# Two changes of order in a two-layer transformer kernel: where the expert rows' loads are issued, and over which steps an attention sequence's tail is dealt

### Which function is being tuned?

```python
# layer 0 attention: 16 sequences, 256 tokens, 16 heads of 8
att1 = einsum('bhtd,bhsd->bhts', q, k) * scale
att2 = einsum('bhtd,tsd->bhts', q, rk)          # rk, rv: relative embeddings
att = softmax(where(causal, att1 + att2, -inf))
y1 = einsum('bhts,bhsd->bhtd', att, v)
y2 = einsum('bhts,tsd->bhtd', att, rv)
x = x + ga * ((y1 + y2) @ Wproj + bproj)
...
# both layers: y[choice, token] is the row that the chosen expert made of the token
x = x + gb * (weight[0] * y[0] + weight[1] * y[1])
```

### Which lines change?

Expert phases: of the 16 row loads only the 4 of the first two chunks are issued inside the expert phase; the other 12 become the first work of SyncE in the phase behind it. Attention of layer 0: the tail of sequence b - 1 moved over the steps of sequence b and the first of b + 1. On TensorE it was, from j = 3 of its own sequence on: values of half 0, heads 0 and 1 | heads 2 and 3 | values of half 1 | denominators and the whole fold | projection. It is now, from j = 1 of the next sequence on: values of half 0, all heads, ahead of the transposes | values of half 1 | denominators and three quarters of the fold | in j = 0 of the sequence after that, the last quarter of the fold ahead of the transposes, and the projection. VectorE normalizes and ScalarE gates in that j = 0 too. The loops go over 69 steps in place of 68.

```diff
+        STEPS = PAIRS + NP + 1
...
-            def values(b, half, heads):
+            def values(b, half):
...
-                for h in heads:
+                for h in range(4):
...
-            def fold(b):
+            def fold(b, groups):
                 pe.wait_ge(rel_masked, NP * (b + 1))
-                for g in range(4):
+                for g in groups:
...
-                x.then_inc(y_done, 1)
+                if groups[-1] == 3:
+                    x.then_inc(y_done, 1)
...
-            for m in range(PAIRS + 4):
+            for m in range(STEPS):
                 b, j = place(m)
+                tail = 1 <= b <= B
                 if exists(m):
                     scores(m)
                 if j == 0:
-                    if exists(m - 1):
-                        turn(m - 1, 0)
-                        values(b - 1, 0, (2,))
-                        turn(m - 1, 1)
-                        values(b - 1, 0, (3,))
-                elif j == 1:
+                    if b >= 2:
+                        fold(b - 2, (3,))
                     if exists(m - 1):
                         turn(m - 1, 0)
                         turn(m - 1, 1)
-                    if b >= 1:
-                        values(b - 1, 1, (0, 1, 2, 3))
+                    if b >= 2:
+                        project(b - 2)
+                elif j == 1:
+                    if tail:
+                        values(b - 1, 0)
+                    if exists(m - 1):
+                        turn(m - 1, 0)
+                        turn(m - 1, 1)
                 elif j == 2:
                     if exists(m - 1):
                         turn(m - 1, 0)
                         turn(m - 1, 1)
-                    if b >= 1:
-                        denominators(b - 1)
-                        fold(b - 1)
+                    if tail:
+                        values(b - 1, 1)
                 else:
                     if exists(m - 1):
                         turn(m - 1, 0)
-                    if b >= 1:
-                        project(b - 1)
+                    if tail:
+                        denominators(b - 1)
                     if exists(m - 1):
                         turn(m - 1, 1)
-                        values(b, 0, (0, 1))
+                    if tail:
+                        fold(b - 1, (0, 1, 2))
                 if exists(m - 1):
                     rel_values(m - 1)
...
+                if j == 0 and b >= 2:
+                    normalize(b - 2)
                 if exists(m - 1):
                     row_sums(m - 1)
-                if j == 0 and 1 <= b:
+                if j == 0 and 1 <= b <= B:
                     invert(b - 1)
-                if b >= 1 and j == 2:
-                    normalize(b - 1)
...
                 if exists(m - 1):
                     copy(m - 1, 0)
-                if j == 3 and b >= 1:
-                    gate(b - 1)
-                if exists(m - 1):
                     copy(m - 1, 1)
                 if exists(m):
                     exp(m)
+                if j == 0 and b >= 2:
+                    gate(b - 2)
...
+LEAD = 2
+
+def choice_rows(sp, k, r, n):
+    for c in range(TOPK):
+        first = c * NT + 4 * n
+        sp.dma_start(r.got[:, c, 4 * n:4 * n + 4, :],
+                     k.y_dram.rearrange("(n p) c -> p n c", p=P)[:, first:first + 4, :]).then_inc(r.rows_in[n], 16)
...
-            for n in range(NCH):
-                for c in range(TOPK):
-                    sp.dma_start(r.got[:, c, 4 * n:4 * n + 4, :], choice_rows(c, n)).then_inc(r.rows_in[n], 16)
+            for n in range(LEAD):
+                choice_rows(sp, k, r, n)
...
+            for n in range(LEAD, NCH):
+                choice_rows(sp, k, r, n)
```

More of the change, by code:

```diff
@@ L959, in chunk, with _ @@
             return 0 <= n < NCH
+        @block.sync
+        def _(sp):
+            for n in range(LEAD, NCH):
+                choice_rows(sp, k, r, n)
         @block.gpsimd
@@ L1764, in count @@
             return j // UNROLL + 1
-        def choice_rows(choice, n):
-            first = choice * NT + 4 * n
-            return k.y_dram.rearrange("(n p) c -> p n c", p=P)[:, first:first + 4, :]
         def moved(j):
```

### Where does the old version spend its time?

The page is one execution under the profiler, slowest core; times in us unless marked ns, Lnnn a source line. Parts: engine busy times, 40 slices in busy tenths (PEclk is TensorE's granted clock), DMA queues, the critical chain, the costliest instruction groups (busy, mean ns, idle before and its releaser), DMA issues. The chain is left out here.

```text
span 1445.2 us, 42520 instructions
## 1 busy us (share of the span) xinstructions
PE 1174.2 (81%) x17496; PEld 969.8 (67%) x17496; DVE 901.3 (62%) x1898; ACT 668.4 (46%) x1380; POOL 568.5 (39%) x650
## 2 busy tenths in 40 slices
PE   6688888898889866778888588899977579999983
PEld 4466676776677755767778444555556569999982
DVE  4578877887788854810000077798975847667654
ACT  5444433443344434033443185576765036666543
POOL 4323422432243010657777300221210448888740
PEclk9999999999999975579999789899996569999996
DMA  7422222222221001044555700000003035555636
GB/s 219 148 44 42 41 39 41 41 44 40 35 43 30 4 24 51 1 136 154 155 159 167 190 15 1 1 2 1 2 3 102 0 123 180 176 178 178 193 112 176
DMA packets 111231, 118.88 MB, mean 82 GB/s; under 512 B 28192, under 2 KB 78592, under 8 KB 110528
## 3 DMA queue, kind: packets, MB, share of 16 engines
q1 hardware_dynamic: 101952, 97.54, 25.1%
q0 software_dynamic: 9088, 18.63, 4.2%
HBM read 98.18 MB, written 21.00 MB: 82 GB/s over the span
## 5 line engine op out<-in xcount | busy, mean ns | idle before, releaser
L1850 ACT ACTIVATE act_x_m<-ps_h_x_m,fc_bias_x_m 128x256 f32<-128x256 f32 (+1 forms) x480 | 190.0, 447 | 183.2 <-PE ps_h_x_m L1808 169.6
L1808 PE MATMUL ps_h_x_m<-x_T_x_m,fc_x_m 128*128 128x256 f32 (+1 forms) x960 | 250.4, 412 | 3.6 <-issue 1.9
L1808 PEld LDWEIGHTS ps_h_x_m<-x_T_x_m,fc_x_m 128*128 128x128 f32 x960 | 233.2, 329 | 8.3 <-issue 3.4
L860 ACT ACTIVATE probT<-ps_t 128x512 f32<-128x512 f32 (+1 forms) x192 | 104.7, 591 | 152.6 <-PE ps_t L710 152.5
L1968 POOL DMA_INDIRECT y_dram<-y_x_m,dest_m x142 | 140.7, 991 | 67.8 <-issue 37.7
L1958 POOL DMA_INDIRECT x_rows_x_m<-h_dram,token_m x142 | 139.9, 985 | 46.8 <-issue 37.6
L1827 PE MATMUL ps_o_x_m<-proj_x_m,act_x_m 128*128 128x128 f32 x1136 | 142.4, 278 | 1.8 <-DVE act_x_m L1872 1.8
L1827 PEld LDWEIGHTS ps_o_x_m<-proj_x_m,act_x_m 128*128 128x128 f32 x1136 | 135.4, 195 | 2.1 <-DVE act_x_m L1872 2.0
L853 ACT ACTIVATE prob<-prob 128x512 f32<-128x512 f32 (+1 forms) x64 | 81.4, 1271 | 104.6 <-DVE prob L808 104.6
L1894 DVE TENSOR_TENSOR y_x_m<-ps_o_x_m,out_rows_m 128x256 f32<-128x256 f32 (+1 forms) x40 | 15.8, 395 | 178.8 <-PE ps_o_x_m L1827 178.8
L710 PE MATMUL ps_t<-ident,prob 128*128 128x128 f32 (+1 forms) x768 | 115.0, 297 | 9.0 <-ACT prob L853 7.4
(11 more groups left out here) (294 smaller groups left out, 2145.8 us busy)
## 6 DMA issues: line engine op xcount, KB each, us to landing
q_spread<-q_dram SPq DMA_DIRECT2D x256, 64.0 KB
fc_x_m<-L_ffn_c_fc SPq DMA_DIRECT2D x40, 256.0 KB
proj_x_m<-L_ffn_c_proj SPq DMA_DIRECT2D x40, 256.0 KB
fc_x_m<-L_ffn_Wi SPq DMA_DIRECT2D x40, 256.0 KB
fc_x_m<-L_ffn_Wg SPq DMA_DIRECT2D x40, 256.0 KB
proj_x_m<-L_ffn_Wo SPq DMA_DIRECT2D x40, 256.0 KB
got_m<-y_dram SPq DMA_DIRECT2D x32, 256.0 KB, 5.1
h_dram<-h_rows_m SPq DMA_DIRECT2D x16, 256.0 KB, 2.3
```

The lines of the kernel that those rows point to most:

```text
L860: act.activation(probT[0:ks, store(m, ch), :, (2 * j + s) % 4, :], ps_t[0:ks, t % 2, :].rearrange("p (g c) -> p g c", g=GROUPS), ACT.Copy) ...
L1808: m = pe.matmul(ps_h[:, l, g, f % 2, 0:w], fc[:, slot, l, f:FF:FK], x_T[:, slot % 2, 0:w], start=True, stop=True)
L1850: m = act.activation(out[:, slot % 2, f, 0:w], ps_h[:, l, g, f % 2, 0:w], ACT.Tanh if l else ACT.Gelu, scale=0.5 if l else 1.0, bias=fc_bi ...
```

### How fast was the old version?

| | before |
|---|---|
| median of 3 runs (lowest to highest), us | 1440.06 (1436.85 to 1450.44) |
| the profiled execution's own time, us | 1447.19 |
| its span in the profile, us | 1445.2 |
| TensorE matmul busy | 1174.2 us (81%) |
| VectorE busy | 901.3 us (62%) |
| ScalarE busy | 668.4 us (46%) |
| GpSimd busy | 568.5 us (39%) |
| mean granted TensorE clock, share of full speed | 0.895 |

### What was predicted before the run?

Issue of row loads was taken to bound the hand-overs, with limits changing by step in the attention. Sum: 1440 - 9 - 6.5 - 11 + 1 = 1414.5, taken as 1415 us, between 1403 and 1427.

### Faster or slower?

Change in run time: -1.2%.

| | before | changed |
|---|---|---|
| median of 10 runs each, us | 1442.72 | 1425.08 |
| ratio, with its 95% interval | | 0.9879 (0.9846 to 0.9912) |
| the profiled execution's span, us | 1445.2 | 1428.0 |
| VectorE busy in it, us | 901.3 | 905.6 |
| TensorE matmul busy in it, us | 1174.2 | 1173.2 |

A forecast was written before the change was run, and what follows sets the result against it.

The forecast's parts named there:

- the one named first: Hand-overs between phases: issuing 16 row loads takes 12.74 and 12.31 us while every other engine waits for the block's end.
- the step from which its gain was to come: Attention step j = 0: TensorE has most to do there, so taking two values of 0.4 to 0.65 us out shortens it.
- The hand-overs: Openings of middle and final phases: 12 loads behind the barrier save 9 us and about 6.5 us.
- the sum: Middle phase: opens about 12 x 0.78 = 9.4 us sooner and can use nearly all, 9 us.
- the landing: Final phase: first weighing waits for it, at 1412.22 + 0.8 + 5.1 = 1418.1 in place of 1424.95.
- The attention: Attention of layer 0: values leave j = 0, work enters j = 3; 0.7 us less per sequence, 11 us in all.
- a sum of 28.3 us over all steps: Attention: TensorE's total wait for VectorE's subtraction ahead of the scores, ascribed to long steps j = 2 and 3.
- one wait of 1.34 us: Attention, sequence shown: TensorE's wait for VectorE's subtraction, taken as typical of the long steps j = 2 and 3.
- The strongest way to a slower kernel: Attention: j = 3 becomes TensorE's step by 0.9 us, the next step delayed 0.8; 27 us lost, 1452 us; slower by over 1%: 0.03.
- The 69th step: Attention loop: one more step costs under 1 us, counted as 1 us.

### Why was the prediction right, and where it was not?

Measured is 17.6 us less (1442.72 to 1425.08, ratio 0.9879, 13 to 22 us), forecast were 25 us less (1415 us, between 1403 and 1427): inside the range, near its upper end. The main cause is the one named first: the other engines no longer wait at a barrier while SyncE issues 12 of the 16 row loads. The loads moved alone make the kernel 15 us faster (ratio 0.9896, 0.9855 to 0.9938); the new attention alone makes it 5 us faster (0.9965, 0.9938 to 0.9993). The first part came for the reason given. The second has the forecast sign by luck: the step from which its gain was to come grew.

**The hand-overs: right.** Forecast were 9 us in the middle phase and 6.5 in the final one; the traces show 9.8 and 7.5. The middle phase did better than the sum because the four loads that stay ahead cost less than 4 x 0.78 us: the phase opens 2.44 us after the first load, in place of the 3.5 us that it would have been. They are in fact free: with none ahead the phase opens 4.72 us after the start of the last scatter, with four 4.74. In the final phase the opening comes 10.7 us sooner by the middle phase's measure, but the first weighing waits for its rows and gains 8.9 us, and 1.4 us of that go again, most of it because the second and third chunk are weighed 2.50 and 2.09 us after the one ahead, each on its landing, while later ones are used up every 1.84. That the weighing would wait for a landing was foreseen, with two sizes wrong that partly cancel: the landing was taken at 5.9 us after the first issue, from the median of all the loads (5.1 us), and the first weighing came at 3.83; the later chunks were to arrive every 1.6 us.

**The attention: mis-sized, by a wrong mechanism.** Forecast were 11 us, 0.7 per sequence, from j = 0, because the values with v leave the step in which TensorE has most to do; j = 3 was to be only just long enough for what came in. Measured are 5 us in timed runs and 7 to 9 us in the traces, and they come from elsewhere. The step j = 0 grew: its shortest form went from 6.12 to 6.40 us, and its mean from 6.91 (6.5 to 6.7 in three other runs of the old attention) to 7.26. It is set by a chain of two engines, TensorE's transposes and ScalarE's copies of them, and the values had filled TensorE's waits in it. Left out altogether, they saved nothing (ratio 0.9986, 0.9955 to 1.0016; shortest step 6.12 us). The quarter of the fold that came in doesn't quite fit the wait for the exponential: the first transposes start 2.04 us after the scores in place of 1.85. In the new attention run alone, the one j = 0 that has neither values nor a tail in it (sequence 1) took 6.12 us.

**Where the attention's gain is.** Step j = 2 had held denominators and the whole fold, so that TensorE was nearly as busy in it as VectorE's chain is long: 6.62 us, of which TensorE waited 0.35 to 0.62. Stalls of TensorE beyond that lengthened it: 7.33 us on average, up to 9.43 (with a stall of 1.17 us it took 7.37). I had read that step as one in which TensorE waits, from a sum of 28.3 us over all steps and from one wait of 1.34 us, which stands at the end of a step j = 3. The stalls in j = 2 were 0.87 us per step and are none in the changed kernel, which is why it takes 6.62 to 6.63 us every time; the 1.09 us that it now has to spare were never needed. With three quarters of the fold left out and nothing else, j = 2 was 6.82 us and the kernel 8 us faster (0.9943, 0.9914 to 0.9972).

Room at the end of a step isn't enough, since it matters where the stall falls. Step j = 3 of before had 1.3 us of it and still took 7.99 to 10.31 us: a stall of 1.84 us inside the scores delayed VectorE, and the step took 10.31 with 1.34 us of waiting left at its end. (It is the very step whose wait of 1.34 us I had taken for room.) Behind the scores a stall is taken up: in j = 3 of the changed kernel, with 0.62 us to spare, one of 0.64 us made the step 0.16 us longer. All stalls in these steps j = 3 are now behind the scores. In j = 0, where TensorE never waits at the end, stalls went from 0.04 to 0.49 us per step, and that is part of its growth.

What the change took from j = 2 (0.7 us) and j = 3 (0.35) it gave back in part in j = 0 (0.35) and j = 1 (0.2): 0.5 us per sequence, 8 over 16.

**The strongest way to a slower kernel** was that j = 3 would become TensorE's step by 0.9 us, with another 0.8 us from normalizing, projection and gate in j = 0. The first did not come: the step takes 7.99 us at its shortest, as before, and with fold and denominators in it TensorE still waits 0.62 us for VectorE at its end in a quiet sequence. In j = 0 what came in cost 0.28 us at the shortest. The 69th step shows no cost: from the last scores to the last addition of the attention it is 23.6 us, and 22.7 to 24.2 with the old one.

Not settled: why no stall falls into j = 2 any more, though its 184 matmuls are over one of the distances (127) at which stalls come. From the scores of step 1 to those of step 64 there were 25 stalls with 20 us before and 20 with 14.5 us after; with three quarters of the fold left out 14 with 8 us. No run moves the stalls without moving the work. Nor is it settled how much of the forecast's 25 us the timed runs miss for a reason: the two parts alone make 15 and 5 us, with intervals of 9 to 21 and 1 to 9.

### What carries over to other kernels?

Transfers that only the next phase needs should not all be issued ahead of the barrier that ends this one: each beyond the fourth cost all engines 0.9 us here. Keep as many ahead as fit into what the barrier waits for anyway, of the numbers tried here (0, 4, 10 and 16) four; more delay everyone, fewer delay the data. In a loop whose steps have different limits, compare the spread of each step's length and not only the mean wait of an engine, and look where in a step its stalls fall: ahead of the hand-over to the engine that sets the length they count in full, behind it the wait at the end takes them up. Work that fills waits for another engine's answer is free where it stands, and taking it out saves nothing.

### What did the runs show of the hardware?

TensorE's stalls in the attention come at fixed distances in its instruction stream. In one stretch of the kernel before the counts between three successive stalls are 37 + 8 + 8 + 74 = 127 and 51 + 1 + 3 + 31 + 16 + 25 = 127 matmuls; over the whole phase the distances are near multiples of that (127, 254, 381, 507, 760). Each matmul has its weight load, so 127 are 254 instructions, and counted over all of TensorE's own instructions in the trace, waits included, the distances are multiples of 256 to within one instruction, in each of four traces (the kernel before, the changed one, the new attention alone, the fold left out). They are waits for instructions: the page's queue q8, of kind "instruction", moves 139 packets, each of 16,384 bytes in the trace, 96 of them in these 441 us, where 256 instructions pass 97 times; and each of the 25 stalls of the kernel before ends 1.24 to 1.53 us after such a packet has ended. Over the eight kernels run here it is 1.19 to 1.63 us for 199 of 200 stalls.

The Trainium skill, page "Runtime: NRT & Kernel Launch", section "Instruction fetch mechanics", says that an engine's instructions are refilled in blocks of 16 KiB, 256 instructions, and that the cost of crossing a block is mostly hidden. The distance and the size agree. Hidden it is here at 72 of 97 crossings; the other 25 cost 0.15 to 3.2 us each, 20 us of 441.

SyncE issued the first four row loads in 0.38 to 0.51 us each, while 16 take 0.78 us each on average. The Trainium skill, page "Trainium Kernel Development and Optimization", section "Key Constraints", says that issuing from several engines saves only the sequencer's issue time. No run here issues from several engines; the issue time of 12 loads itself, moved behind a barrier, was worth 15 us.

Whether a step j = 0 of the kernel before is short goes with the clock. Five of the 13 take 6.12 us at full granted clock (1.00); the other eight take 7.12 to 7.64 us with a mean of 0.76 to 0.78, a mix of the levels 2.4 and 1.2 GHz. Ahead of one of 7.45 us (mean 0.77) TensorE had waited 1.34 us for VectorE, and in it 0.44 us for ScalarE. A step of 6.12 us had nearly the same waits, 1.29 and 0.44 us, so these rows don't tell what makes the clock fall.
